# A Mamba block and a routed expert layer in one kernel: the residual's moments move from VectorE to ScalarE, routing marks change their layout and engine, and the last unit is finished in another order

**Profiler page.** One profiled execution on the slowest core, in us unless ns is written; L12 is line 12 of the kernel. 1 busy time (PEld: TensorE's weight loads), 2 busy tenths in 40 slices (PEclk: granted clock), 3 DMA queues, 4 the chain that ended last, 5 costly groups with the idle time before them and its releaser, 6 DMA issues.

```text
span 1588.9 us, 19882 instructions
## 1 busy us (share of the span) xinstructions
PE 1422.8 (90%) x5560; PEld 809.2 (51%) x5560; DVE 1311.1 (83%) x1948; ACT 889.9 (56%) x1624; POOL 1174.9 (74%) x775
## 2 busy tenths in 40 slices
PE   5988988989988989898898898779999999999995
PEld 2333434444443334343343433238789989966663
DVE  7999999999999999999999989984654455556766
ACT  5647658667567375674866735437454444422444
POOL 1667667676676569898898985887777777777773
PEclk9999999999999899999999988999999999999998
DMA  6322423424324323342222322268767777743432
GB/s 203 107 86 102 138 89 119 135 72 143 120 83 152 109 87 125 119 137 98 97 98 88 111 78 65 91 242 259 211 200 199 199 196 201 199 104 79 111 108 69
DMA packets 172792, 207.80 MB, mean 131 GB/s; under 512 B 17682, under 2 KB 137234, under 8 KB 163730
## 3 DMA queue, kind: packets, MB, share of 16 engines
q1 hardware_dynamic: 154290, 169.28, 33.8%
q0 software_dynamic: 16384, 33.59, 7.5%
q10 hardware_dynamic: 2016, 3.67, 0.8%
HBM read 129.40 MB, written 77.07 MB: 130 GB/s over the span
## 4 chain that ended last, share of the span: by engine, by line
PE 43%; DVE 16%; ACT 16%; issue 14%; POOL 8%; DMA 1%; SPq 1%; DVEq 0%; ACTq 0%; POOLq 0%
ACT ARENA L1216 7%; PE Y L794 6%; DVE RB L1586 6%; PE RB L994 5%; POOL ARENA L1430 5%; PE RB L1018 5%; PE PAB L994 4%; DVE ARENA L1592 4%; PE RB L970 3%; PE PAB L725 3%; PE Y L1007 2%; PE Y L983 2%; POOL xs_scratch L384 2%; PE RB L958 2%; PE RB L960 2%
## 5 line engine op out<-in xcount | busy, mean ns | idle before, releaser
L1430 POOL TENSOR_TENSOR ARENA<-ARENA 128x2048 f32<-128x2048 f32 x127 | 575.6, 4533 | 161.3 <-DVE ARENA L1592 159.8
L1592 DVE TENSOR_TENSOR_SCAN ARENA<-ARENA,RB 128x1024 f32<-128x1024 f32 x256 | 585.4, 2287 | 9.7 <-DVE RB L1586 0.9
L794 PE MATMUL Y<-ARENA,idf 128*128 128x512 f32 x1024 | 504.6, 616 | 14.2 <-POOL ARENA L1430 13.8
L1216 ACT ACTIVATE ARENA<-dl,Aneg 128x510 f32<-128x510 f32 x512 | 337.3, 709 | 190.1 <-DVE ARENA L1592 189.2
L1586 DVE TENSOR_TENSOR RB<-xc,RB 128x1024 f32<-128x1024 f32 x256 | 309.7, 1210 | 2.8 <-PE RB L775 2.7
L1524 POOL DMA_INDIRECT rows<-ys_scratch,IDX x256 | 245.2, 958 | 86.7 <-issue 80.3
L794 PEld LDWEIGHTS Y<-ARENA,idf 128*128 128x128 f32 x1024 | 198.0, 197 | 196.2 <-issue 151.2
L775 PE MATMUL RB<-bcs,selb 96*128 96x512 bf16 x512 | 160.8, 397 | 106.8 <-DVE ARENA L1592 102.9
L384 POOL DMA_INDIRECT xs_scratch<-stage,IDX x144 | 142.5, 990 | 61.3 <-issue 35.4
L775 PEld LDWEIGHTS RB<-bcs,selb 96*128 96x128 bf16 x512 | 41.1, 100 | 282.5 <-DVE ARENA L1592 188.2
L384 POOL DMA_INDIRECT xs_scratch<-hsb,IDX x112 | 111.6, 996 | 34.2 <-issue 34.2
(11 more groups left out here) (183 smaller groups left out, 1940.2 us busy)
## 6 DMA issues: line engine op xcount, KB each, us to landing
ARENA<-c_scratch SPq DMA_DIRECT2D x64, 1024.0 KB, 5.0
xs_scratch<-zrow SPq DMA_DIRECT2D x88, 256.0 KB, 6.6
xg<-xs_scratch SPq DMA_DIRECT2D x88, 256.0 KB
ys_scratch<-yo SPq DMA_DIRECT2D x88, 256.0 KB
xn_scratch<-xn SPq DMA_DIRECT2D x16, 256.0 KB, 2.4
xn2T_scratch<-xn2T SPq DMA_DIRECT2D x16, 256.0 KB, 2.1
ARENA<-in_gate_upT SPq DMA_DIRECT2D x4, 1024.0 KB, 11.8
rows<-ys_scratch,IDX POOLq DMA_INDIRECT x256, 2.5
```

The lines of the kernel that those rows point to most:

```text
L794: t = pe.matmul(Y[h][:], idf[:], state[k % H_RING][:, i * UT:(i + 1) * UT], start=False, stop=p == NPAIR - 1 and i == NP2 - 1)
L1216: t = act.activation(a[:, i, :, 1:SEQ], dl[:, u % 2, h, :, 1:SEQ], ACT.Exp, scale=Aneg[:, h, n:n + 1])
L1430: pool.tensor_tensor(state_pair[p % (H_RING // NH)], state_pair[p % (H_RING // NH)], Cq[n % CQ_RING][:, at_c:at_c + CW].unsqueeze(1).to_br ...
L1592: dve.tensor_tensor_scan(state[k % H_RING], decay[k % A_RING], RB[k % 2][:], 0.0, ALU.mult, ALU.add).then_inc(s_scan, 1)
```

**Timings so far.**

| what | value |
|---|---|
| runs, us | 1592.25, 1595.09 and 2929.74; median 1595.09 |
| the profiled execution: its own time, its span | 1590.73 us, 1588.9 us |
| busy over the span | TensorE 1422.8 us (90%), VectorE 1311.1 (83%), GpSimd 1174.9 (74%), ScalarE 889.9 (56%) |
| mean granted clock of TensorE | 0.966 |
| busy in the 64.00 us from 400 to 464 us, one unit of the scan stage | VectorE 62.69, TensorE 56.80, GpSimd 44.66, ScalarE 42.60 |
| busy in the 400 us from 1100 to 1500 us, groups and shared chunks | TensorE 394.49, GpSimd 299.26, VectorE 222.51, ScalarE 170.73 |
| chain of waits, behind the last chunk of the scan stage | at 1060.80 us, 12.12 us, DMA ARENA<-in_gate_upT |
| chain of waits, last piece of TensorE | ends at 1565.54 us |

**Reference program.**

```python
def ref(x, ...):                                   # x: 32 x 256 x 128, float32
    x = x + layernorm(mamba(layernorm(x)))
    return x + layernorm(moe(layernorm(x)))

def mamba(x):
    x_inner, z = split(x @ W_in.T, 2)
    x_conv = silu(depthwise_causal_conv(x_inner, w_conv, b_conv))     # 256 channels
    delta, B, C = split(x_conv @ W_x.T, [256, 256 + 16])
    delta = softplus(delta @ W_dt.T + b_dt)
    state_t = exp(delta_t * A) * state_{t-1} + B_t * x_t              # 16 states a channel
    y_t = sum_s state_t * C_t + x_t * D
    return (y * silu(z)) @ W_out.T

def moe(x):                                        # 32 experts, the 4 best of each token
    scores = softmax(x @ router_w.T + router_bias)
    w, idx = top_k(scores, 4);  w = w / w.sum()
    out = sum_k w_k * down[idx_k](silu(gate[idx_k](x)) * up[idx_k](x))
    return out + (silu(x @ sgate.T) * (x @ sup.T)) @ sdown.T
```

**Modification.** Six things change.

1. The moments of the residual stream (`x2_moments`) leave VectorE's `bn_stats` and `bn_aggr`. ScalarE sums four tiles with a Copy, makes the negative mean, sums the squares about it, and then goes on to the logarithm and the exponential. They stand between the x and the z gates.
2. `keep` moves from GpSimd to ScalarE. Marks of part 0 are still made by GpSimd and ScalarE, those of part 1 by VectorE, those of part 2 as before.
3. `onehot` [k, tile, expert] becomes `picked` [k, expert, tile], and `place` and `prod` turn likewise.
4. VectorE's second gate goes behind chunk 4, and the out projection's moments behind chunk 13 instead of 12; `silu_x` waits for chunks and sums rather than for both gates.
5. Half of the down weights is loaded behind all four quarters of the gate and up weights instead of behind the first; on TensorE the last out projection goes ahead of a transposition.
6. For the last unit, the sixteen weighted rows are added first and the shared product last, in two halves in two banks; the batches of the final normalization are cut at 0, 5, 9, 12, 14, 15, 16 instead of 0, 5, 10, 14, 15, 16.

```diff
 # ScalarE
+                def keep(b):
+                    if not has(b):
+                        return
+                    mine = slice(b * TPU, (b + 1) * TPU)
+                    act.wait_ge(s_i8, b + 1)
+                    act.activation(V8[:, mine, :], v8s[:], ACT.Copy).then_inc(s_keep, 1)
+                    act.activation(I8F[:, mine, :], i8s[:, :, 0:TOPK], ACT.Copy).then_inc(s_keep, 1)
...
+                def x2_moments(b):
+                    if not has(b):
+                        return
+                    act.wait_ge(s_res, b + 1)
+                    if b > 0:
+                        act.wait_ge(s_nnm, b)
+                        act.wait_ge(s_stx, 16 * b)
+                        act.wait_ge(s_T2, b)
+                    for j in range(TPU):
+                        t = act.activation(xn2[:, j, :], X2[:, b * TPU + j, :], ACT.Copy, accum_out=nsum[:, j:j + 1])
+                    t.then_inc(s_nsum, 1)
+                    act.wait_ge(s_nsum, b + 1)
+                    act.activation(nng[:], nsum[:], ACT.Copy, scale=-1.0 / DM).then_inc(s_nng, 1)
+                    act.wait_ge(s_nng, b + 1)
+                    for j in range(TPU):
+                        t = act.activation(xn2[:, j, :], X2[:, b * TPU + j, :], ACT.Square, bias=nng[:, j:j + 1],
+                                           accum_out=nsq[:, j:j + 1])
+                    t.then_inc(s_nsq, 1)
...
                     if f > 1:
-                        act.wait_ge(s_yg, NH * (f - 1))
+                        act.wait_ge(s_bx, (f - 1) * NCH)
+                        act.wait_ge(s_sum, (f - 2) * NCH + NH)
                     act.activation(xc[:, f % 2, h, :], PX[h][:], ACT.Silu, bias=bcv[:, h:h + 1]).then_inc(s_xc[h], 1)
...
                     decays(u, 6)
+                    keep(u - 3)
                     decays(u, 7)
                     silu_x(u + 1, 0)
                     mark(u - 3)
                     silu_x(u + 1, 1)
+                    x2_moments(u - 2)
...
-                    rstd(nmv, nln, nrs, nng, s_nmv, s_nln, s_nrs, s_nng, u - 2)
+                    x2_rstd(u - 2)
 # VectorE
-                    return dve.tensor_tensor(onehot[:, :, begin * TPU:end * TPU, :],
-                                             ief[:].unsqueeze(1).unsqueeze(1).to_broadcast([P, TOPK, T, NE]),
-                                             I8F[:, (first + begin) * TPU:(first + end) * TPU, :].rearrange("p j k -> p k j")
-                                             .unsqueeze(3).to_broadcast([P, TOPK, T, NE]), ALU.is_equal)
+                    return dve.tensor_tensor(picked[:, :, :, begin * TPU:end * TPU], experts_of((end - begin) * TPU),
+                                             picks_of(first, begin, end), ALU.is_equal)
+
+                def mark_unit(b):
+                    if has(b) and 0 < PART_OF[b] < NPART - 1:
+                        q = PART_OF[b]
+                        mark(q, b - PARTS[q][0], b + 1 - PARTS[q][0]).then_inc(s_oh, 1)
...
-                    step(dve.tensor_reduce(idxf[:, ks, 0:T], prod[:, :, 0:T, :], AX.X, ALU.add))
+                    step(dve.tensor_reduce(idxf[:, ks, 0:T], prod[:, :, :, 0:T].rearrange("p k e j -> p k j e"), AX.X, ALU.add))
...
                     gate(u - 1, 0)
-                    gate(u - 1, 1)
-                    x2_moments(u - 2)
...
-                    for k in range(4, ROUTE_CHUNK):
+                    chunk(u, 4)
+                    gate(u - 1, 1)
+                    mark_unit(u - 3)
+                    for k in range(5, ROUTE_CHUNK):
                         chunk(u, k)
                     route(u)
...
-                    for k in range(10, 13):
+                    for k in range(10, 14):
                         chunk(u, k)
                     out_moments(u - 1)
-                    for k in range(13, 16):
+                    for k in range(14, 16):
                         chunk(u, k)
 # TensorE, counts and places: rhs of the matmuls over the marks
-                                          weights[:], onehot[:, k, 0:T, es].rearrange("p j e -> p e j"),
+                                          weights[:], picked[:, k, es, 0:T],
 # the last unit, VectorE: add_last at its added_chunk, then add_last_shared
+                def add_last_shared():
+
+                    v, o = UNITS - 1, output_of_shared(UNITS - 1)
+                    dve.wait_ge(s_fmv, UNITS - 1)
+                    for j in range(TPU):
+                        total = SH[:, v * TPU + j, :]
+                        half = 2 * j // TPU
+                        dve.wait_ge(s_y, o + 1 + half)
+                        dve.tensor_tensor(total, total, PY[(o + half) % 2][:, j * P:(j + 1) * P], ALU.add).then_inc(s_ev, 1)
+                        dve.wait_ge(s_ev, o + 1 + j)
+                        t = dve.bn_stats(fst[:, j, :], total)
```

More of the change, by code:

```diff
@@ L233, in mamba_moe_kernel @@
             mo = msb("mo", [P, TPU, DM])
-            nst = msb("nst", [P, TPU, 6])
-            nmv = msb("nmv", [P, TPU, 2])
+            nsum = msb("nsum", [P, TPU])
+            nsq = msb("nsq", [P, TPU])
             nln = msb("nln", [P, TPU])
@@ L251, in mamba_moe_kernel, with picks_of, experts_of @@
             ones32 = msb("ones32", [P, NE])
-            onehot = msb("onehot", [P, TOPK, MAXT, NE], BF16)
+            picked = msb("picked", [P, TOPK, NE, MAXT], BF16)
+            def picks_of(first, begin, end):
+                return (I8F[:, (first + begin) * TPU:(first + end) * TPU, :].rearrange("p j k -> p k j").unsqueeze(2)
+                        .to_broadcast([P, TOPK, NE, (end - begin) * TPU]))
+            def experts_of(tiles):
+                return ief[:].unsqueeze(1).unsqueeze(3).to_broadcast([P, TOPK, NE, tiles])
             keepgoing = msb("keepgoing", [P, NE // 2, MAXT])
             incl = msb("incl", [P, NE, MAXT])
-            away = incl[:].rearrange("p e j -> p (e j)")[:, 0:TOPK * TPU * NE].rearrange("p (k j e) -> p k j e", k=TOPK, j=TPU)
-            place = msb("place", [P, MAXT, NE])
-            prod = msb("prod", [P, TOPK // 2, MAXT, NE])
+            away = incl[:].rearrange("p e j -> p (e j)")[:, 0:TOPK * TPU * NE].rearrange("p (k e j) -> p k e j", k=TOPK, j=TPU)
+            place = msb("place", [P, NE, MAXT])
+            prod = msb("prod", [P, TOPK // 2, NE, MAXT])
             cnti, cnts, cntf = msb("cnti", [P, NE], I32), msb("cnts", [P, NE], I32), msb("cntf", [P, NE])
@@ L323, in mamba_moe_kernel @@
             s_mng, s_mnm, s_nng, s_nnm = msem("s_mng"), msem("s_mnm"), msem("s_nng"), msem("s_nnm")
-            s_res, s_nst, s_nmv, s_nln, s_nrs = (msem(n) for n in ("s_res", "s_nst", "s_nmv", "s_nln", "s_nrs"))
+            s_res, s_nsum, s_nsq, s_nln, s_nrs = (msem(n) for n in ("s_res", "s_nsum", "s_nsq", "s_nln", "s_nrs"))
             s_xn2, s_T2, s_xn2T = msem("s_xn2"), msem("s_T2"), msem("s_xn2T")
@@ L419, in add_chunk @@
             def add_chunk(v):
[L421 removed]
+                return min(4 + 77 * (v - ADDED_IN_GROUPS) // 10, UNITS * HST - 2)
             def shared_chunk(u):
@@ L431, in shared_first @@
             def shared_first(u):
-                return u in EARLY or shared_chunk(u) < added_chunk(u)
+                return u in EARLY or u < UNITS - 1 and shared_chunk(u) < added_chunk(u)
             def finished_chunk(u):
@@ L603, in _ @@
                 gate_up_quarter(1)
+                sp.wait_ge(s_cm, UNITS * NPAIR - 2)
+                weights_in(WD[:, 0:NE // 2, :], downT[:, 0:NE // 2, :], s_dw)
                 sp.wait_ge(s_cm, UNITS * NPAIR - 1)
@@ L967, in shared_down @@
                         pe.wait_ge(s_ev, o - 1)
+                    last_unit = n == UNITS - 1
                     for j in range(TPU):
+                        if last_unit and j == TPU // 2:
+                            pe.wait_ge(s_ev, o)
+                        to = PY[(o + last_unit * (2 * j // TPU)) % 2]
                         for mm in range(HST):
-                            t = pe.matmul(PY[o % 2][:, j * P:(j + 1) * P], hsb[n % 2][:, mm, j * P:(j + 1) * P], sdw[:, mm, :],
+                            t = pe.matmul(to[:, j * P:(j + 1) * P], hsb[n % 2][:, mm, j * P:(j + 1) * P], sdw[:, mm, :],
                                           start=mm == 0, stop=mm == HST - 1)
-                    t.then_inc(s_y, 1)
+                        if last_unit and j == TPU // 2 - 1 or j == TPU - 1:
+                            t.then_inc(s_y, 1)
                 def tokens_T(g):
@@ L1029, in _ @@
                 sum_states(last, 15)
-                transposed2(last - 1)
                 tokens_T(0)
                 out_proj(last)
+                transposed2(last - 1)
                 pe.wait_ge(s_ew, 64)
@@ L1086, in mark @@
-                    if q == NPART - 1:
+                    if not has(b) or PART_OF[b] > 0:
                         return
-                    first = PARTS[q][0]
                     act.wait_ge(s_away, b + 1)
```

(60 more changed lines are left out.)

22 lines of the change are left out of this document (7 added, 15 removed).

**Effect.** New time over old: 0.9947, so faster.

The changed kernel takes 1584.48 us (median of five runs, 1584.24 to 1585.38) against 1592.99 us before; the ratio is 0.9947, 95% interval 0.9931 to 0.9963. It is faster, by half a per cent and not by more than two.

What follows compares the result with a forecast made beforehand. VectorE was taken to pace the scan stage until TensorE binds. The terms, 1595 - 38 + 4 - 2 - 3 - 5 = 1551 us, plus 5 us for VectorE gaps that only move, gave 1556 us, range 1536 to 1580 us.

Steps and rivals of the forecast that it cites:

- the price of the marks: Scan stage: VectorE takes over the marks of six units at about 0.6 us each, adding 4 us.
- GpSimd is not on the path: Scan stage: GpSimd, busy 44.66 us of a 64.00 us unit, gets lighter but does not set the pace; no gain counted.
- The placements gain 2 us from operands in a row: Two placements inside the scan stage: operands in a row may gain 2 us together.
- 2.7 us a body from the moments and the moved steps: Scan stage, 14 bodies: VectorE saves 2.0 us a body from moments and 0.7 us from moved steps, 38 us in all.
- ScalarE's part: Scan stage: ScalarE's added passes, about 4.5 us, fit its idle time of 8.3 us a unit and cost nothing.
- a term of minus 3 us: Weights, which the chain waits 12.12 us for: the load that steps back gains some 3 us.
- The end, minus 5 us: Kernel's end: sixteen weighted additions made before the last product leave four additions there, saving 5 us.
- The way to the other side: Scan stage: late z gates and decays make VectorE wait about 2.5 us a unit; 1590 us; within 2% had chance 0.31.

**Why the prediction was wrong.**

The forecast was 1556 us, with 1536 to 1580 us as its range; 1584.48 us lies above it. The direction was right; a gain of 39 us was forecast (from 1595) and 8.5 us measured (from 1592.99).

**The main cause.** The change made 13.15 us in the scan stage where the sum had 36, and the start of the expert groups behind that stage gave 11.3 us of them back by the eviction of group 5, the copy of its result out of PSUM. From the last scan to that eviction the kernel before took 42.8 us and the changed one 54.2 us. What was left is half a per cent. Three edits to the changed kernel's 1584.48 us size the parts: six marks given back to GpSimd and ScalarE, 1579.1 us; the old layout of the marks, places and products, 1574.74 and 1576.06 us; two waits at the start of the groups taken out, 1582.52 us, which is not clear of the noise.

**The step that failed first: the price of the marks.** A mark writes which expert each pick is, 128x512. Six of them on VectorE were put at 0.6 us each, by a gate of the same 512 elements. They took 3.59 us each, 21.5 us together and not 4. A gate reads one of its operands from PSUM, and took 0.66 us inside a GpSimd multiplication as well (twelve of twelve). A mark reads both from SBUF, and each of the six ended 0.90 to 0.93 us after the GpSimd multiplication (4.53 us long, also on SBUF) that was running when it began; the same mark without one took 1.07 us. That a mark waits for GpSimd is measured; that it does so by the place of its operands is read from the contrast with the gates. Turning the layout back left the marks at 3.23 us, so their short inner runs explain only 0.36 us. The Trainium skill, "SBUF — State Buffer", section "Who interferes with whom", says that a VectorE instruction with two SBUF inputs contends with a GpSimd instruction that reads SBUF, and that the one issued later is blocked until the first ends. The trace agrees: none of the six ended before the multiplication did, and each had ended 0.93 us after it at the latest.

**GpSimd is not on the path: wrong in a third of the bodies.** All loads were read from one stretch of 64 us, which is not one body (bodies there took 61.3 us) and has no scattering of rows: GpSimd 44.66 us. Where the scattering is added it had 58.35 us of 64 in the kernel before and has 58.73 after. In the changed kernel VectorE, with the marks, still sets these bodies, with no idle time over 0.3 us in any; GpSimd's limit lies just below. With the marks given back to GpSimd, VectorE had 21.5 us less to do and the last scan came only 6.1 us earlier, with bodies of 62 us in place of 59.4. Taking 1.1 us more of GpSimd's work out of each of these bodies took 3.9 us off four of them, but unevenly: two gave 2.1 and 1.2 us, two 0.5 and 0.1. So a saving on VectorE alone left them at about 62 us, by GpSimd first and by TensorE and ScalarE close behind it. Before the change these bodies stood at 62.1 to 64.7 us, which limits what was there to win.

**The placements gain 2 us from operands in a row: the other sign.** The matmuls that count gained: 326 ns in place of 820 ns for the same 384 columns. But the reduction over experts now steps 96 bytes between its elements, and took 3963 ns in place of 1753 ns, four times in the scan stage, 8.8 us. With the old layout put back alone the last scan came 8.3 us earlier and two runs took 1574.74 and 1576.06 us: the new layout costs more than it brings, and of the single edits this one gave the most time back. The Trainium skill, "SBUF — State Buffer", section "Specifications (TRN2)", gives 16-byte lines, with a penalty for each access that goes to a new one; the direction agrees, with 2.58 ns an element where the elements are 96 bytes apart against 1.14 where they lie in a row.

**2.7 us a body from the moments and the moved steps: right mechanism, too large.** Bodies without scattering went from 61.3 to 59.4 us, 1.9 us. Four statistics of 279 ns overlap and take 0.87 us from first to last, the aggregations 0.38 us, so the moments were 1.25 us and not 1.75. The rest is idle time that did go, as forecast: VectorE's wait for the out projection, 0.62 us a body, is 0.0 after. No run takes these moves back alone. ScalarE's part was priced at nothing in these bodies, and that held: the eight passes, 3.2 us with their read-outs, fell into its wait for the z products.

**The seam: a term of minus 3 us stood where 11.3 us were lost.** The forecast took 3 us from loading half of the down weights later. The first gate-up product came 13.5 us behind the last scan, 12.4 before, so nothing was gained there against the kernel before. Then VectorE waited 3.07 us for a 64 KB store behind 6 MB of weights. The moments that are free in a scan body are not free here: ScalarE's step for the last unit, ahead of group 6, grew from 3.14 to 6.37 us while TensorE and VectorE waited. With these two waits removed the eviction of group 5 stood 47.9 us behind the last scan instead of 54.2. The rest, 5.1 us, is 1.0 us until the first product, 3.0 us up to the eviction of group 0 at a granted clock of 0.68 and 0.64 instead of 1.00, and 1.0 us at group 1, beside a wait for gathered rows. Why the clock was lower there is open. With the order of the weights put back alone the first product came 16.8 us behind the last scan and the kernel took 1586.58 us: the new order is 3.3 us better at that point, is not the loss, and shows no gain in time.

**The end, minus 5 us: nearly right.** From the eviction of the last group to the end took 180.3 us before and 176.4 after. The additions were not hidden under the last product, as the step had it; they still run in a row, 6.9 us earlier, and the product's four additions follow them. From TensorE's last piece to the end took 23.4 us before and 19.6 after, so the 3.8 us are all made there; no run separates the order of the additions from the new batches.

**The way to the other side** that was named, late z gates and decays, did not come about: VectorE's idle time ahead of its multiplications fell from 2.8 to 0.0 us. A forecast of 1590 us stood there, and 1584.48 is near it, but by other causes.

With all three edits together (marks back on GpSimd and ScalarE, old layout, the two waits gone) the kernel took 1568.29 us, ratio 0.9833. What is left of the change then gains 1.7%, against 0.5% for the whole.

**What to carry to other kernels.**

Before a VectorE step is moved or added, see which of its operands lie in SBUF and what GpSimd does at that moment: two SBUF operands beside a long GpSimd operation cost the rest of that operation, here 2.5 us on 1.07. Read the load of every engine in each kind of body, as the engine that is free in one (44.66 of 64) can limit another (58.73 of 64), and expect a second limit close behind the first. A lead won in a stage counts only behind the seam: look there for what the next stage waits for, a small store behind large loads or a step that was free only in a gap. And turn a layout for the sum over all that reads it: a faster matmul does not pay for a reduction at more than twice the time.

**What the runs showed of the hardware.**

A single short operation waits as a mark does, though it reads one tensor and not two: the scalar addition that begins the tile count, 32 elements, took 2.92 us from 534.72 us in the changed kernel; it ended at 537.64, just behind a GpSimd multiplication that ended at 537.58. The kernel before shows it too (3.19 us from 947.35 us, ending 0.06 us behind the multiplication). With none running, at 1130.62 us, it took 0.18 us. GpSimd's multiplications took 4.5 to 4.6 us in all of these, as they do elsewhere.

A pause of TensorE can cost twice. After it had waited 3.19 us, to 1070.56 us, eight products took 3.78 us that take 1.99 us otherwise; the granted clock was 0.50 from 1070 to 1075 us, the lower of its two levels (1.2 and 2.4 GHz), and 0.66 over 10 us. After 4.17 us, to 1095.47 us, they took 3.77 us again, at 0.50 from 1095 to 1100. In the kernel before the clock was 1.00 in the same stretches. A shorter wait went either way: after 2.56 us, to 1061.12 us in the changed kernel, the products took 1.99 us at a clock of 1.00; after 2.55 us in the kernel without the two waits they took 2.57 us, at 0.68. The two stretches of the changed kernel:

```profile
1070.00:1080.00 10.00, 9.44 (x43) 8.37 (x44) 2.96 (x10) 4.86 (x11) 7.66 (x8) 0.66 1.00 319
1090.00:1100.00 10.00, 5.83 (x25) 4.80 (x24) 2.14 (x6) 6.24 (x20) 7.56 (x9) 0.69 0.51 148
```

The columns are those of the stretches shown first: busy time of TensorE, its weight load, VectorE, ScalarE and GpSimd, then the clock, the share of the transfers and GB/s. In the first the transfers are full (1.00). They were as full from 1050 to 1067 us (1.01), when a 64 KB store issued at 1050.48 us behind six weight loads took 16.45 us to land; the 256 KB stores of the scan stage's normalized rows have a median of 2.4 us over the whole kernel.
